# A decoder layer in one kernel: self attention with a new order of its work by half rounds

**Trace summary.** One profiled execution on the slowest core, in us unless ns is written; L12 is line 12 of the kernel. 1 busy time (PEld: TensorE's weight loads), 2 busy tenths in 40 slices (PEclk: granted clock), 3 DMA queues, 4 the chain that ended last, 5 costly groups with the idle time before them and its releaser, 6 DMA issues. The chain is left out here.

```text
span 1761.5 us, 28086 instructions
## 1 busy us (share of the span) xinstructions
PE 1463.1 (83%) x10464; PEld 1198.1 (68%) x10464; DVE 1090.9 (62%) x2065; ACT 723.2 (41%) x1736; POOL 762.4 (43%) x573
## 2 busy tenths in 40 slices
PE   7886777778777877777777864799999999999998
PEld 5665566566565765666656653688788888888886
DVE  4344655565556555565555554778778787878775
ACT  5443645455455454454455542323223232323321
POOL 2330655555455455553645563433333332424310
PEclk9998978889889888898898976899999999999999
DMA  9998575574666655666556583322213031222000
GB/s 317 328 276 241 103 135 99 106 159 81 120 148 109 147 99 109 153 108 144 103 101 137 97 174 145 149 72 78 75 70 119 30 119 52 98 71 78 24 19 25
DMA packets 378278, 212.16 MB, mean 120 GB/s; under 512 B 337072, under 2 KB 337200, under 8 KB 374448
## 3 DMA queue, kind: packets, MB, share of 16 engines
q1 hardware_dynamic: 378160, 210.63, 48.6%
HBM read 76.37 MB, written 50.33 MB: 72 GB/s over the span
## 5 line engine op out<-in xcount | busy, mean ns | idle before, releaser
L597 POOL TENSOR_TENSOR shared<-a_probs,shared 128x768 f16<-128x768 f32 (+1 forms) x192 | 351.1, 1834 | 176.6 <-DVE shared L759 100.3
L661 ACT ACTIVATE a_probs<-a_score,a_neg_max 128x128 f32<-128x128 f32 (+3 forms) x512 | 262.3, 531 | 399.3 <-DVE a_neg_max L750 313.2
L750 DVE TENSOR_REDUCE a_neg_max<-a_score 128x2 f32<-128x256 f32 (+3 forms) x256 | 195.7, 815 | 86.1 <-PE a_score L873 85.4
L44 PE MATMUL a_gemm<-a_xt_hi,w_self_hi 128*128 128x512 f32 x256 | 118.2, 462 | 77.0 <-DVE a_yt_lo L724 27.5
L899 PEld LDWEIGHTS a_out_y<-a_v,a_turned 128*128 128x128 f16 x1280 | 114.1, 110 | 45.5 <-issue 37.6
L899 PE MATMUL a_out_y<-a_v,a_turned 128*128 128x96 bf16 x1280 | 127.6, 225 | 19.3 <-DVE a_y_sum L769 11.9
L1147 POOL TENSOR_TENSOR b_probs<-b_probs,b_row_scale 128x1024 f32<-128x1024 f32 x32 | 61.2, 1912 | 176.1 <-DVE b_row_scale L1348 176.1
L900 PE MATMUL a_out_y<-a_v,a_turned 128*128 128x64 bf16 x1280 | 124.9, 209 | 0.0
L865 PE MATMUL a_score<-a_qk 32*128 32x384 f32 (+3 forms) x1536 | 99.1, 381 | 29.6 <-DVE a_qk L729 21.8
L1117 POOL TENSOR_TENSOR b_rstd<-b_var,b_minus_half 128x1 f32<-128x1 f32 x64 | 35.2, 549 | 198.5 <-DVE b_var L1269 198.4
L44 PE MATMUL b_score<-b_m_hi,b_xt_hi 128*128 128x512 f32 x256 | 105.4, 412 | 12.7 <-DVE b_m_lo L1304 9.0
(11 more groups left out here) (184 smaller groups left out, 4080.4 us busy)
## 6 DMA issues: line engine op xcount, KB each, us to landing
m_dram<-c_m_out SPq DMA_DIRECT2D x8, 2048.0 KB, 13.7
vw_dram<-shared SPq DMA_DIRECT2D x32, 512.0 KB, 8.3
shared<-m_dram SPq DMA_DIRECT2D x8, 2048.0 KB, 7.8
b_vw_raw<-vw_dram SPq DMA_DIRECT2D x8, 2048.0 KB, 7.8
c_w_raw<-w_group_dram SPq DMA_DIRECT2D x7, 1280.0 KB, 11.1
xn<-x_dram SPq DMA_DIRECT2D x8, 1024.0 KB, 6.7
a_x_res<-x_dram SPq DMA_DIRECT2D x8, 1024.0 KB, 7.6
x_dram<-a_x_res SPq DMA_DIRECT2D x32, 256.0 KB, 3.0
```

What stands on the lines that cost most here:

```text
L44: last = nc.tensor.matmul(out, a, b, start=start and n == 0, stop=stop and n == 2)
L597: nc.gpsimd.tensor_tensor(part(u, 1), probs[:, u % PROB_SLOTS, 0:2 * columns_of(u // 2)], part(u, 0), ALU.subtract).then_inc(parts_ready, 1)
L661: ins = nc.scalar.activation(probs[:, u % PROB_SLOTS, to:to + width], score[:, j, at:at + width], ACT.Exp, bias=neg_max[:, c:c + 1], accum ...
L750: ins = nc.vector.tensor_reduce(neg_max[:, c:c + 2], score[:, 2 * half:2 * half + 2, at:at + width], AX, ALU.max, negate=True)
```

**Starting point.**

| What | Value |
| --- | --- |
| median of 3 runs | 1761.47 us |
| the profiled execution, its own time | 1763.63 us |
| its span | 1761.5 us |
| granted TensorE clock, mean | 0.921 |
| TensorE busy | 1463.1 us (83%) |
| VectorE busy | 1090.9 us (62%) |
| GpSimd busy | 762.4 us (43%) |
| ScalarE busy | 723.2 us (41%) |
| weighing matmuls of self attention, first and last start | 194.1 and 1066.6 us |

**Computes.**

```python
x = x + self_attention(layernorm(x))

def self_attention(x, Wq, bq, Wk, bk, Wv, bv, Wo, bo):
    q = einsum('btc,hcd->bhtd', x, Wq) + bq[None, :, None, :]
    k = einsum('btc,hcd->bhtd', x, Wk) + bk[None, :, None, :]
    v = einsum('btc,hcd->bhtd', x, Wv) + bv[None, :, None, :]
    scores = einsum('bhtd,bhsd->bhts', q, k) * 32 ** -0.5
    probs = softmax(scores + causal, axis=-1)
    y = einsum('bhts,bhsd->bhtd', probs, v)
    return y.transpose(0, 2, 1, 3).reshape(8, 512, 512) @ Wo + bo
```

**Change tried.** The rule that spread the products evenly over the rounds (by estimated lengths, split in two halves of a batch entry) is replaced by a table of 24 half rounds that names the steps of each. TensorE does the steps of a half round, then weighs one unit, twice per round. ScalarE and VectorE drain banks at new places: `soon` holds what a half round fills before its last product (and every xt and yt), `late` the rest. ScalarE drains between the two units of exponentials and after them, ahead of its copy of parts; VectorE takes the output sums between the two maxima, and its copy of parts behind them. GpSimd and the DMA issues follow the new table. Buffers and operations are the same.

```diff
@@ -358,17 +358,29 @@
 
 
 STEPS = {"xt": 1, "yt": 1, "qk": KT, "v": 2 * KT, "o": KT}
-LENGTH = {"xt": 2, "yt": 2, "qk": 3, "v": 1.5, "o": 3}
-
-
-def beside_rounds(uses, rounds, length):
-
-    out, done = [[] for _ in range(rounds)], 0
-    for b, kind, n in uses:
-        for k in range(STEPS[kind]):
-            out[min(rounds - 1, int(done / length * rounds))].append(((b, kind, n), k))
-            done += LENGTH[kind]
-    return out
+
+
+
+
+
+BESIDE_UNITS = (
+
+    [("v", 1, 0, 8)], [("yt", 0, -1, 1)],
+    [("yt", 1, -1, 1), ("qk", 2, 0, 3)], [("qk", 2, 0, 1), ("qk", 3, 0, 2)],
+    [("qk", 3, 0, 2), ("v", 2, 0, 2)], [("v", 2, 0, 6)],
+
+    [("v", 3, 0, 6)], [("v", 3, 0, 2), ("qk", 4, 0, 2)],
+    [("qk", 4, 0, 2), ("qk", 5, 0, 1)], [("qk", 5, 0, 3)],
+    [("qk", 6, 0, 4)], [("yt", 2, -1, 1)],
+
+    [("yt", 3, -1, 1), ("qk", 7, 0, 3)], [("qk", 7, 0, 1), ("o", 0, -1, 2)],
+    [("o", 0, -1, 2), ("o", 1, -1, 1)], [("o", 1, -1, 3)],
+    [("o", 2, -1, 4)], [("xt", 0, 1, 1)],
+
+    [("xt", 1, 1, 1), ("o", 3, -1, 4)], [("xt", 2, 1, 1)],
+    [("xt", 3, 1, 1), ("qk", 0, 1, 3)], [("qk", 0, 1, 1), ("qk", 1, 1, 2)],
+    [("qk", 1, 1, 2), ("v", 0, 1, 2)], [("v", 0, 1, 6)],
+)
 
 
 def self_attention(nc, x, self_split, bias_self, bo, x1_dram, xn, ident, vw_stored, m_dram, m_raw):
@@ -384,31 +396,33 @@
 
 
     AHEAD = [(0, "xt", k) for k in range(KT)] + [(0, *u) for u in (("qk", 0), ("qk", 1), ("v", 0))]
-
-    def early(b):
-        uses = [(b, "v", 1)] + [(b - 1, "yt", 1)] * (b > 0) + [(b, "qk", 2)] + [(b - 1, "yt", 2)] * (b > 0)
-        uses += [(b, "qk", 3), (b, "v", 2)] + [(b - 1, "yt", 3)] * (b > 0)
-        return uses + [(b, "v", 3), (b, "qk", 4), (b, "qk", 5)] + [(b - 1, "o", 0)] * (b > 0)
-
-    def late(b):
-        uses = [(b, "qk", 6), (b, "qk", 7)] + [(b + 1, "xt", 0)] * (b + 1 < B)
-        for t in range(1, TT):
-            uses += [(b - 1, "o", t)] * (b > 0) + [(b + 1, "xt", t)] * (b + 1 < B)
-        return uses + [(b + 1, "qk", 0), (b + 1, "qk", 1), (b + 1, "v", 0)] * (b + 1 < B) + [(b, "yt", 0)]
-
-    LAST = [(B - 1, "yt", n) for n in range(1, QUADS)] + [(B - 1, "o", t) for t in range(TT)]
-
-    def length(uses):
-        return sum(LENGTH[kind] * STEPS[kind] for _, kind, _ in uses)
-
-    BESIDE = [steps for b in range(B) for steps in (*beside_rounds(early(b), NR // 2, length(early(1))),
-                                                    *beside_rounds(late(b), NR // 2, length(late(1))))]
-    USES = AHEAD + [use for b in range(B) for use in early(b) + late(b)] + LAST
+    BESIDE, stepped = [], {}
+    for b in range(B):
+        for at, beside in enumerate(BESIDE_UNITS):
+            unit = []
+            for kind, n, to, steps in beside:
+                use = (b + to, kind, n)
+                if 0 <= b + to < B:
+                    unit += [(use, stepped.get(use, 0) + k) for k in range(steps)]
+                    stepped[use] = stepped.get(use, 0) + steps
+            if b == B - 1 and at in (2 * NR - 5, 2 * NR - 1):
+                unit.append(((b, "yt", 0 if at == 2 * NR - 5 else 1), 0))
+            BESIDE.append(unit)
+    LAST = [(B - 1, "yt", 2), (B - 1, "yt", 3)] + [(B - 1, "o", t) for t in range(TT)]
+    USES = AHEAD + [use for unit in BESIDE for use, k in unit if k == 0] + LAST
     NUMBER = {use: u for u, use in enumerate(USES)}
+
+    def soon(u):
+
+        return [use for use in FILLED[u] if use[1] in ("xt", "yt") or use != BESIDE[u][-1][0]]
+
+    def late(u):
+        return [use for use in FILLED[u] if use not in soon(u)]
+
     FILLED = [[use for use, k in steps if k == STEPS[use[1]] - 1] for steps in BESIDE]
 
     def round_filling(use):
-        return [r for r, uses in enumerate(FILLED) if use in uses][0]
+        return [u // 2 for u, uses in enumerate(FILLED) if use in uses][0]
 
 
     X_RES_AT = [round_filling((b - 1, "o", TT - 1)) + 1 if b else 1 for b in range(B)]
@@ -553,7 +567,7 @@
             for r in range(B * NR + 1):
                 for u in units_of(r - 1):
                     turn_parts(u)
-                for use in FILLED[r - 1] if r else []:
+                for use in FILLED[2 * r - 2] + FILLED[2 * r - 1] if r else []:
                     if use[1] == "o":
                         store_x1(use[0], [use[2]])
                     if use[1:] == ("xt", KT - 1) and use[0] + 1 < B:
@@ -608,14 +622,14 @@
             values_third(0, 0)
             for r in range(B * NR + TT):
                 b, at = divmod(r, NR)
+                for use in FILLED[2 * r - 4] + FILLED[2 * r - 3] if 1 < r < B * NR else []:
+                    if use[1] == "v":
+                        values_third(use[0], use[2])
                 for u in units_of(r - 1):
                     parts_lo(u)
                 if is_round(r - BEHIND - 1):
                     for i in tiles_of(r - BEHIND - 1):
                         divided(r - BEHIND - 1, i)
-                for use in FILLED[r - 1] if 0 < r <= B * NR else []:
-                    if use[1] == "v":
-                        values_third(use[0], use[2])
                 if at == 4 and b + 1 < B:
                     reciprocal_deviation(b + 1)
                 for n, t in [(n, t) for n in range(B) for t in range(TT)]:
@@ -678,15 +692,19 @@
 
             act.wait_ge(vw_stored, XG * 64 + 64)
             for r in range(B * NR):
-                for u in units_of(r):
-                    exps(u)
+                exps(2 * r)
+                for use in soon(2 * r):
+                    high_part(use)
+                exps(2 * r + 1)
+                for use in late(2 * r) + soon(2 * r + 1):
+                    high_part(use)
                 parts_hi(2 * r)
-                for use in FILLED[r - 1] if r else []:
+                for use in late(2 * r + 1):
+                    high_part(use)
+                for use in FILLED[2 * r - 2] + FILLED[2 * r - 1] if r else []:
                     if use[1] == "v":
                         values_second(use)
-                for use in FILLED[r]:
-                    high_part(use)
-            for use in LAST[:QUADS - 1]:
+            for use in LAST[:2]:
                 high_part(use)
 
         @block.vector
@@ -780,13 +798,15 @@
             dve.wait_ge(vw_stored, XG * 64 + 64)
             for r in range(B * NR):
                 b, at = divmod(r, NR)
+                row_max(2 * r)
+                if is_round(r - BEHIND - 1):
+                    outputs(r - BEHIND - 1)
+                row_max(2 * r + 1)
+                for use in late(2 * r - 1) if r else []:
+                    low_part(use)
                 if r:
                     parts_hi(2 * r - 1)
-                for u in units_of(r):
-                    row_max(u)
-                if is_round(r - BEHIND - 1):
-                    outputs(r - BEHIND - 1)
-                for use in FILLED[r]:
+                for use in soon(2 * r) + late(2 * r) + soon(2 * r + 1):
                     low_part(use)
                 if b + 1 < B:
                     if at < TT:
@@ -798,13 +818,14 @@
                     if at in (5, 6):
                         ln_normalise(b + 1, 2 * (at - 5))
                         ln_normalise(b + 1, 2 * (at - 5) + 1)
+            for use in late(2 * B * NR - 1):
+                low_part(use)
             parts_hi(2 * B * NR - 1)
             outputs(B * NR - BEHIND - 1)
-            for use in LAST[:2]:
-                low_part(use)
+            low_part(LAST[0])
             outputs(B * NR - 2)
             outputs(B * NR - 1)
-            for use in LAST[2:]:
+            for use in LAST[1:]:
                 low_part(use)
 
         @block.tensor
@@ -908,24 +929,24 @@
             for r in range(B * NR):
                 scores(r)
                 mask(r)
-                for step in BESIDE[r]:
-                    step_of_product(*step)
-                for u in units_of(r - BEHIND):
-                    weigh(u)
-
-            whole_product(LAST[0])
+                for half in range(2):
+                    for step in BESIDE[2 * r + half]:
+                        step_of_product(*step)
+                    if is_round(r - BEHIND):
+                        weigh(2 * (r - BEHIND) + half)
+
             for u in units_of(B * NR - 2):
                 weigh(u)
-            whole_product(LAST[1])
+            whole_product(LAST[0])
             pe.wait_ge(probs_ready, 2 * B * NR)
-            pe.wait_ge(gemm_drained, drained(LAST[1]))
-            for use in LAST[QUADS - 1:]:
+            pe.wait_ge(gemm_drained, drained(LAST[0]))
+            for use in LAST[2:]:
                 for k in range(KT - 1):
                     step_of_product(use, k)
             for u in units_of(B * NR - 1):
                 weigh(u)
-            whole_product(LAST[2])
-            for use in LAST[QUADS - 1:]:
+            whole_product(LAST[1])
+            for use in LAST[2:]:
                 step_of_product(use, KT - 1)
 
 
```

**Predicted.** TensorE, idle about 200 us on late-drained banks, paced self attention; three near limits of about 6 us would not mesh, giving 8.0 us per round. 96 times 1.2 us saved, 115 us, gave 1646 us, range 1590 to 1730.

**Effect.**

| | before | after |
| --- | --- | --- |
| median | 1761.45 us (4 runs) | 1588.93 us (4 runs, 1584.01 to 1591.52) |
| span of the profiled execution | 1761.5 us | 1589.4 us |
| first to last start of the weighing | 194.1 to 1066.6 us | 188.6 to 896.1 us |
| per round (over 96) | 9.09 us | 7.37 us |
| mean granted clock of the span | 0.921 | 0.953 |

One run of the kernel with the even split (experiment 2) fell in a slower state of the chip and is left out of its figures.

A forecast was written before the change was run, and what follows sets the result against it.

The forecast's parts named there:

- some 200 us of it are idle: Self attention weighing: TensorE sets the pace, busy only 77%; some 2.1 us of each round idle, about 200 us.
- the prediction's 141 us: Of about 160 us TensorE waited in self attention from 380 us on, 141 us end on VectorE's low part.
- ScalarE's order makes the bank late: Each round ScalarE runs four exponentials, copy of parts and values before draining banks; TensorE stands 3.4 us.
- The drain between the exponentials helps: ScalarE drains an early-filled bank between the two pairs of exponentials; no separate size given.
- 6.1 us of TensorE work per round at full clock: TensorE per round at full clock: 4.0 us of products, 1.1 of scores, 1.0 of weighing.
- The three near limits: Per round: TensorE work 6.1 us, scores-to-scores loop about 6 us, transposes 5.6 us; they won't mesh.
- 8.0 us per round: Self attention round expected after the change, 1.2 us less than about 9.2 us, as near limits won't mesh.
- The loop: From scores over the first maximum, both exponential pairs and one drain back to scores: about 6 us.
- 115 us come back: Self attention: 96 rounds times 1.2 us less, of the 200 us idle, part of it as higher clock.
- The way to lose: ScalarE waiting for a bank delays next scores, later copies make weighing await transposes; 0.3 us more per round gives 1790 us.
- The round's start value: Length of a self attention round before the change, taken as about 9.2 us.
- 5.6 us of work per round for the DMA engines: Transposes in self attention fill 0.6 of the DMA engines, 5.6 us per round, one of three near limits.

The follow-up runs named there:

- experiment 2: New kernel with the old product order and even split put back, by half rounds; new drain places and weighing between halves kept: 1660.7 us, ratio 0.9397.

**Why the time fell further than predicted.**

The main cause is that TensorE no longer waits for its two product banks. A bank comes free when ScalarE has written the high part of its product and VectorE then the rest. From the first weighing of values to the last, TensorE's waits for VectorE's part fell from 175 us to 18 us. ScalarE works in order, and it used to drain the banks behind four exponentials, a copy of parts and a copy of values. With ScalarE's drains and VectorE's whole order put back and all else new, 127 us of the 172.5 us were lost (1716.3 us against 1588.9 us) and the waits for banks were 96 us. With VectorE's order alone put back the kernel took 1605.9 us with 12 us of such waits, so 110 us lie with the place of ScalarE's drains. The table, which says when a bank is asked for, is the second cause: the old even split with all else new took 1660.7 us, 72 us more. The parts overlap, so their prices don't add up: a drain is only early enough in relation to the next request, and each of the two lowers what the other leaves.

Point by point:

- *TensorE sets the pace of self attention, and some 200 us of it are idle, mostly waiting for drained banks.* Right: 206.5 us idle, 175.2 us of it waits for drains. Of these, 21.8 us were scores that waited for the drained queries and keys themselves, so up to 153 us were waits for a free bank; the prediction's 141 us have 18.8 us of such scores in them.
- *ScalarE's order makes the bank late.* Right. With the kernel before and only ScalarE's drain moved ahead of its two copies, the time was 1702.6 us, 57 us less.
- *The drain between the exponentials helps.* Right: without it the new kernel took 1632.4 us, 43.5 us more.
- *6.1 us of TensorE work per round at full clock.* Right: its busy time is 630.4 / 96 = 6.57 us per round at a clock of 0.94, which is 6.2 us at full clock.
- *The three near limits (TensorE's work, the loop from scores through the exponentials back to scores, the transposes) won't mesh, so 8.0 us per round.* This step failed. It was an allowance of 1.9 us per round that no row stood behind, and the measured round is 7.37 us, 1.3 us above the 6.1 us. About 0.5 us of that is the clock, which is still not full, and 77.1 / 96 = 0.80 us is idle time. Waits for exponentials, the loop's own, cost 4.3 us in all, 0.04 us per round; the transposes 35.6 us, 0.37 us; the drains 18.4 us, 0.19 us; late output sums 13.9 us, 0.14 us. The loop is about as long as forecast: in two rounds of the trace in a row the last exponential ends 5.0 us (with a drain between the pairs) and 5.6 us (without) behind the start of the scores. It is seldom met because TensorE comes to the next scores later still: in three rounds in a row the exponentials end at 551.3, 557.2 and 564.4 us and the next scores start at 552.2, 558.8 and 564.7 us.
- *Of 200 us idle 115 us come back, part of it as a higher clock.* The mechanism was right and the size wrong: 129 us of idle time went, and busy time fell by another 36 us. The clock was named but had no term of its own. In the kernel before, matmuls of 512 columns right behind a wait of 3.4 us start 0.43 us apart, and 0.23 us apart some microseconds later, the lower and the higher clock level (1.2 and 2.4 GHz):

```profile
start us, us, engine line op out<-in xcount [idle before <-releaser]
619.80 0.80 PE L44 MATMUL a_gemm<-a_xt_hi,w_self_hi 128*128 128x512 f32 x1 [3.37 <-DVE a_v_rest L736]
...
620.39 0.63 PE L44 MATMUL a_gemm<-a_xt_lo,w_self_hi 128*128 128x512 f32 x1
...
620.82 0.63 PE L44 MATMUL a_gemm<-a_xt_hi,w_self_lo 128*128 128x512 f32 x1
...
624.72 0.39 PE L44 MATMUL a_gemm<-a_xt_hi,w_self_hi 128*128 128x512 f32 x1
...
624.96 0.39 PE L44 MATMUL a_gemm<-a_xt_lo,w_self_hi 128*128 128x512 f32 x1
...
625.19 0.40 PE L44 MATMUL a_gemm<-a_xt_hi,w_self_lo 128*128 128x512 f32 x1
```

The Trainium skill's "TensorE: Matmul & The Clock Gate" gives 426.7 ns cold and 215.7 ns warm for that width (section "Wait — 56ns, not 53.3ns?"), and describes a kernel that falls back to the lower level at every repeated wait (section "HAM oscillation — how this bites in real kernels"). The trace agrees in the first figure and shows some 230 ns for the second. It agrees with the fallback in the rows above, and in the mean clock, 0.88 before and 0.94 after with fewer waits.

- *The way to lose, ScalarE waiting for a bank between the exponentials, and weighing waiting for transposes.* ScalarE's waits for TensorE at its drains come to 21 us (28 us in the kernel before) and hold up hardly anything, as scores wait 4.3 us for exponentials. With the old even split they come to 81 us, and scores still wait only 4.9 us. The second half is true and cost 29 us more than before, far less than the bank waits gave.

The forecast took 1.2 us off each of 96 rounds, 115 us. Measured, the stretch of weighing is 165.0 us shorter, 1.72 us per round, and what lies outside it 7.1 us. The 57 us between the forecast of 1646 us and the measured 1588.9 us are made up so: idle time alone gave 14 us more than the whole 115 us, busy time gave 36 us as the clock rose, for which the sum had no term, and 7 us lie outside the stretch, mostly before the first weighing, where the first two rounds stand. The round's start value was also a little long: 872.5 / 96 is 9.09 us and not 9.2 us.

What stays open: whether the 35.6 us for transposes could be won by making the parts earlier, or come from the transposes themselves. With VectorE's old order, in which its copy of parts comes first, they were 11.9 us, but waits behind output sums rose to about 62 us from 16 us and the kernel took 17 us more. No run changed the place of that copy alone.

**What to carry to other kernels.**

Where an engine that works in order serves both a long local chain (here the exponentials) and a resource that the bottleneck waits for (here two PSUM banks), try putting the short operation that frees the resource into the chain, at the first point where its input is ready; here a drain of 0.7 us between two pairs of exponentials brought 43.5 us, and the scores, which come next in that chain, waited 4.3 us in all instead of 3.0 us. Plan the requests of the bottleneck together with the drains, since either alone leaves much: 1716 us with the new requests alone and 1661 us with the new drains alone, against 1589 us with both. When forecasting, price each limit that comes near by its own slack in the trace, and count idle time of TensorE twice: as time, and as the clock that comes back with it: here the stretch lost 129 us of idle time, and its matmuls took 36 us less, at a mean granted clock of 0.94 in place of 0.88.

**What the runs showed of the hardware.**

The DMA engines' busy share over the stretch from the first to the last weighing rose from 0.63 to 0.80 with the same transposes in less time, and yet a transpose took about as long from issue to landing. The profile's view of the transposed probabilities ends in this line before:

```profile
DMA to landing us min/median/max: 3.6/4.2/9.5
```

And in this line after:

```profile
DMA to landing us min/median/max: 3.6/4.3/9.5
```

The median rose by 0.1 us only, and the longest is the same. So the higher busy share did not make the usual transpose longer here. The prediction had counted the transposes, with 5.6 us of work per round for the DMA engines, among the limits that would hold the round at 8.0 us; with the measured round of 7.37 us that work is 0.80 x 7.37 = 5.9 us. Whether the few transposes that TensorE waited for were among the longer ones isn't shown.
